# One kernel, attention and a mixture of experts: a new order of the attention's turn, with the sum of attention and x moved to VectorE

### What is the reference?

```python
# x: 16 x 128 x 256, ctx_512: 16 x 128 x 64 (keys and values at once: 8 heads of 8; 32 query heads of 8)
x = x + _L0_xattn_ref(_layernorm(x, axis=-1), ctx_512, ctx_512)
x = x + _L0_ffn_ref(_layernorm(x, axis=-1), L0_ffn_router_w, L0_ffn_gate_w, L0_ffn_up_w, L0_ffn_down_w)
...
# _L0_xattn_ref
scores = jnp.einsum('bkgsd,bktd->bkgst', qh, kh) * scale
attn = jax.nn.softmax(scores, axis=-1) / DROPOUT
out = jnp.einsum('bkgst,bktd->bkgsd', attn, vh)
...
# _L0_ffn_ref: 32 experts, inner width 96, the best 4 of each row
probs = jax.nn.softmax((x @ router_w.T).astype(jnp.float32), axis=-1)
rw, sel = jax.lax.top_k(probs, TOP_K)
rw = rw / jnp.sum(rw, axis=-1, keepdims=True)
...
w_tok = jnp.sum(jnp.where(sel == e, rw, 0.0), axis=-1)
h = jax.nn.silu(x @ gw.T) * (x @ uw.T)
acc = acc + w_tok[:, None] * (h @ dw.T)
```

### What was edited?

The order of small pieces within the turn is changed on all engines. On TensorE the fp32 pieces stand in three places of a turn rather than five: the transposes of the sums and the second sum of values (u=0), the other transposes of sums with the router's transposes (u=2), the router's logits with the first sum of values (u=5). The ranks are computed at u=7 of the turn of tile b-2 rather than at u=1 of the next. The PSUM banks of the query transposes and of the sums' transposes are assigned anew. VectorE does the sum of attention and x in every turn; it was GpSimd's but for the last tile. GpSimd makes the high part of the keys of chunks 1 to 3 and joins their parts, which was VectorE's. The first norm of chunk 1 moves from ahead of the pipeline into turn -1, that of chunk 3 from turn 3 to turn 1. ScalarE converts seven of the sixteen parts of the down weights in the last turns (four before), and 20 matmuls without a result stand in the last two turns where there were 14.

```diff
-DOWN_HIGH_AT = {(B, 7): range(0, 3), (B + 1, 2): range(3, 4)}
-BUSY_AT = {(B, 3): 3, (B, 4): 2, (B, 6): 2, (B + 1, 0): 3, (B + 1, 4): 2, (B + 1, 6): 3}
+DOWN_HIGH_AT = {(B, 4): range(0, 3), (B + 1, 4): range(3, 7)}
+BUSY_AT = {(B, 0): 3, (B, 2): 2, (B, 5): 4, (B, 7): 5, (B + 1, 2): 2, (B + 1, 5): 4}
...
-NORMS_AT = {0: 2, UNROLL - 1: 3}
+for turn, chunk in ((-1, 1), (0, 2), (1, 3)):
+    NORMS_AT.update({(turn, u): [(chunk, STATS[u])] for u in range(4)})
...
-        qt_ps = [ps[:, n, :] for n in (0, 1)]
+        qexp_ps = [ps[:, n, :] for n in (0, 1)]
+        qmax_ps, back_ps = ps[:, 1, :], ps[:, 0, :]
...
# TensorE
                     if u == 1:
                         do(queries_for_exp, b, 1)
-                        do(route_rank, b.plus(-3))
+                    if u == 2:
+                        do(transpose_sums, b.plus(-1), 1)
+                        do(route_transpose, b.plus(-2))
                     if u == 3:
                         do(queries_for_max, b.plus(2), 0)
-                        do(transpose_sums, b.plus(-1), 1)
-                    if u == 4:
-                        do(route_transpose, b.plus(-2))
                     if u == 5:
+                        do(route_logits, b.plus(-2))
                         do(sum_values, b, 0)
                     if u == 6:
                         do(queries_for_exp, b.plus(1), 0)
-                        do(route_logits, b.plus(-2))
+                    if u == 7:
+                        do(route_rank, b.plus(-2))
                         do(queries_for_max, b.plus(2), 1)
...
# VectorE
+            def add_attention(b):
+
+                dve.wait_ge(divide_v.sem, divide_v.at("att1", b))
+                alone(dve)
+                row = row_of(x2, b)
+                nc.vector.tensor_tensor(row, row, att[:, :], ALU.add).then_inc(x2_added, 1)
...
-                    if 0 <= b.k < B // UNROLL - 1 and u == 1:
-                        high_keys(b.k + 1)
-                    if 0 <= b.k < B // UNROLL - 1 and u == 6:
-                        join_parts(b.k + 1)
...
                     if u == 0:
-                        do(norm2, b2, "sq")
-                    if u == 1:
-                        do(norm2, b2, "corr")
-                        do(reciprocals, b1, 0)
-                        do(norm2, b2, "rstd")
-                        do(divide, b1, 0)
-                        do(norm2, b2, "shift")
                         do(places, b3, "at")
-                    if u == 2:
                         do(places, b3, "pos")
                         do(count, b3)
-                    if u == 4:
+                    if u == 1:
+                        do(reciprocals, b1, 0)
+                        do(divide, b1, 0)
+                    if u == 3:
                         do(reciprocals, b1, 1)
                         do(divide, b1, 1)
-                        if b1.k == B - 1:
-                            add_attention(dve, nc.vector, b1)
+                        do(add_attention, b1)
+                    if u == 5:
+                        do(norm2, b1, "stats")
                     if u == 6:
-                        do(norm2, b1, "stats")
                         do(norm2, b1, "aggr")
+                        do(choose, b2, "idx")
                         do(norm2, b1, "ve")
-                    if u == 7:
-                        do(choose, b2, "idx")
                         do(choose, b2, "hot")
                         do(keep_top, b2)
+                    if u == 7:
+                        for name in ("sq", "corr", "rstd", "shift"):
+                            do(norm2, b1, name)
...
-            for name in norm1_v.names[:-4]:
-                norm1(1, name)
             attention(dve, turn)
...
# GpSimd
+            def high_keys(c):
+
+                pool.wait_ge(k_in[c], 16)
+                pool.wait_ge(krows_v.sem, krows_v.at("rows", Idx(0, c - 1)))
+                nc.gpsimd.tensor_scalar(khigh[:, :], chunk_keys(c), cst[:, C_SPLIT:C_SPLIT + 1], None, ALU.mult).then_inc(krows_v.sem, 1)
+
+            def join_parts(c):
+
+                raw = chunk_keys(c)
+                pool.wait_ge(krows_v.sem, krows_v.at("low", Idx(0, c)))
+                nc.gpsimd.tensor_tensor(raw.bitcast(F32R), khigh[:, :].bitcast(F32), raw, ALU.add).then_inc(krows_v.sem, 1)
```

More of the change, by code:

```diff
@@ L59 @@
 DOWN_PARTS = 16
-DOWN_HIGH_AT = {(B, 7): range(0, 3), (B + 1, 2): range(3, 4)}
-BUSY_AT = {(B, 3): 3, (B, 4): 2, (B, 6): 2, (B + 1, 0): 3, (B + 1, 4): 2, (B + 1, 6): 3}
+DOWN_HIGH_AT = {(B, 4): range(0, 3), (B + 1, 4): range(3, 7)}
+BUSY_AT = {(B, 0): 3, (B, 2): 2, (B, 5): 4, (B, 7): 5, (B + 1, 2): 2, (B + 1, 5): 4}
 TABLE_FIRST = 13
-NORMS_AT = {0: 2, UNROLL - 1: 3}
+STATS, AGGRS, NEWTON = ("stats0", "stats1", "stats2", "stats3"), ("aggr0", "aggr1", "aggr2", "aggr3"), ("sq", "corr", "rstd", "shift")
+NORMS_AT = {}
+for turn, chunk in ((-1, 1), (0, 2), (1, 3)):
+    NORMS_AT.update({(turn, u): [(chunk, STATS[u])] for u in range(4)})
+    NORMS_AT[turn, 4] = [(chunk, name) for name in AGGRS]
+    NORMS_AT[turn, 5] = [(chunk, "ve")]
+    NORMS_AT[turn, 7] = [(chunk, name) for name in NEWTON]
 RESULTS_FROM = FIRST_PAGES + RING + TOP_K
@@ L340, in down_part @@
             return slice(k * n, (k + 1) * n)
[L342 to L346, removed]
         @block.sync
@@ L504, in _, with transpose_q @@
         def _(pe):
-            def transpose_q(b, q, done):
+            def transpose_q(b, q, to, done):
                 for g in range(G):
                     src = qrow[:, b.slot, q, g, :, :, :].rearrange("p j n d -> p (j n d)")
-                    last = nc.tensor.transpose(qt_ps[q][:, g * S:(g + 1) * S].bitcast(F32R), src, identr[:, :])
+                    last = nc.tensor.transpose(to[:, g * S:(g + 1) * S].bitcast(F32R), src, identr[:, :])
                 last.then_inc(done, 1)
             def queries_for_max(b, q):
[L513 to L516, removed]
+                if q == 0:
+                    pe.wait_ge(query_p.sem, query_p.at("blank", b))
+                if q:
+                    pe.wait_ge(qmax_copied, b.times(NQ, q))
+                elif live(b.plus(-2)):
+                    pe.wait_ge(qexp_copied, b.times(NQ, -NQ))
+                elif live(b.plus(-1)):
+                    pe.wait_ge(qmax_copied, b.times(NQ))
+                transpose_q(b, q, qmax_ps, qmax_t)
             def queries_for_exp(b, q):
                 pe.wait_ge(max_taken, b.times(KVH, G * (q + 1)))
[L520 to L524, removed]
+                if q:
+                    if live(b.plus(1)):
+                        pe.wait_ge(qmax_copied, b.times(NQ, 2 * NQ))
+                    else:
+                        pe.wait_ge(qexp_copied, b.times(NQ))
+                elif live(b.plus(-2)):
+                    pe.wait_ge(divide_v.sem, divide_v.at("att1", b.plus(-2)))
+                elif live(b.plus(-1)):
+                    pe.wait_ge(qexp_copied, b.times(NQ, 1 - NQ))
+                transpose_q(b, q, qexp_ps[q], qexp_t)
             def scores_for_max(b, u):
@@ L562, in transpose_sums @@
                 pe.wait_ge(sums_copied, b.times(NQ, q + 1))
-                if live(b.plus(1)):
-                    pe.wait_ge(qexp_copied, b.times(NQ, NQ + q + 1))
+                if q:
+                    pe.wait_ge(divide_v.sem, divide_v.at("att0", b))
+                elif live(b.plus(1)):
+                    pe.wait_ge(qexp_copied, b.times(NQ, NQ + 1))
+                else:
+                    pe.wait_ge(divide_v.sem, divide_v.at("att1", b.plus(-1)))
                 for g in range(G):
-                    last = nc.tensor.transpose(qt_ps[q][:, g * S:(g + 1) * S], otrans[:, q, g * S:(g + 1) * S], ident)
+                    last = nc.tensor.transpose(back_ps[:, g * S:(g + 1) * S], otrans[:, q, g * S:(g + 1) * S], ident)
                 last.then_inc(sums_back, 1)
@@ L625, in turn @@
                     if (b.k, u) in BUSY_AT:
-                        if (b.k, u) == (B, 3):
+                        if (b.k, u) == (B, 0):
                             pe.wait_ge(max_taken, KVH * B)
@@ L717, in _, with high_keys, join_parts @@
             nc.vector.memset(warm[:, 0, :], 0.0).then_inc(zeroed_v, 1)
[L719 to L731, removed]
+            def high_keys():
+                dve.wait_ge(k_in[0], 16)
+                nc.vector.tensor_copy(khigh[:, :], chunk_keys(0)).then_inc(krows_v.sem, 1)
+            def join_parts():
+                raw, high = chunk_keys(0)[:, NQ * S:], khigh[:, NQ * S:].bitcast(F32)
+                dve.wait_ge(krows_v.sem, krows_v.at("low", Idx(0, 0)))
+                nc.vector.scalar_tensor_tensor(raw.bitcast(F32R), high, cst[:, C_SPLIT:C_SPLIT + 1], raw,
                                                ALU.mult, ALU.add).then_inc(krows_v.sem, 1)
@@ L776, in norm1 @@
                     nc.vector.scalar_tensor_tensor(shift1[:, bs], mv1[:, bs, 0], -1.0, rstd1[:, bs], ALU.mult, ALU.mult).then_inc(inc, 1)
[L778 to L783, removed]
```

(56 more changed lines are left out.)

6 lines of the change are left out of this document (1 added, 5 removed).

### Where does the old version spend its time?

The page is one execution under the profiler, slowest core; times in us unless marked ns, Lnnn a source line. Parts: engine busy times, 40 slices in busy tenths (PEclk is TensorE's granted clock), DMA queues, the critical chain, the costliest instruction groups (busy, mean ns, idle before and its releaser), DMA issues.

```text
span 357.0 us, 10170 instructions
## 1 busy us (share of the span) xinstructions
PE 318.1 (89%) x2157; PEld 241.2 (68%) x2158; DVE 279.7 (78%) x1104; ACT 259.1 (73%) x705; POOL 213.7 (60%) x270
## 2 busy tenths in 40 slices
PE   0888988999999999999979979999999989989950
PEld 0654555566665666666545779999998978979940
DVE  7899999888888888888565677777657885877774
ACT  1458888798999999998856457777776765767840
POOL 1433323667766666665677137777776674776770
PEclk9999999999999999999995999999999998999995
DMA  7869811222676897611222546556677797677744
GB/s 245 209 174 316 285 31 45 79 91 88 204 204 207 241 315 228 207 50 61 78 77 108 146 137 186 182 183 194 208 223 223 257 283 249 207 234 217 215 130 139
DMA packets 45895, 63.84 MB, mean 179 GB/s; under 512 B 9619, under 2 KB 36382, under 8 KB 45856
## 3 DMA queue, kind: packets, MB, share of 16 engines
q1 hardware_dynamic: 37936, 46.07, 44.8%
q0 software_dynamic: 7632, 17.07, 13.0%
q10 hardware_dynamic: 288, 0.26, 0.2%
HBM read 37.93 MB, written 27.53 MB: 183 GB/s over the span
## 4 chain that ended last, share of the span: by engine, by line
PE 59%; DVE 12%; issue 11%; POOL 7%; DMA 7%; ACT 1%; POOLq 1%; DVEq 0%; SPq 0%; ACTq 0%
PE ps L672 13%; PE ps L534 9%; PE ps L557 7%; PE ps L544 6%; PE ps L666 5%; PE ps L509 4%; POOL slots L1294 4%; DVE qrow L788 4%; DMA results<-probs,dest 3%; PE ps L693 3%; PE ps L566 3%; PE ps L690 3%; PE ps L678 2%; PE ps L691 2%; DMA x<-x_in_dram 2%
## 5 line engine op out<-in xcount | busy, mean ns | idle before, releaser
L1346 POOL DMA_INDIRECT results<-probs,dest x95 | 100.2, 1055 | 49.3 <-issue 25.2
L788 DVE TENSOR_REDUCE qrow<-ps 128x4 fp32r<-128x512 f32 x128 | 86.1, 684 | 9.4 <-PE ps L534 8.6
L1294 POOL DMA_INDIRECT slots<-slotrow,pos x64 | 64.6, 1009 | 40.4 <-issue 23.7
L1142 ACT ACTIVATE probs<-ps 128x512 f32<-128x512 f32 x128 | 75.2, 601 | 7.0 <-PE ps L544 6.3
L672 PE MATMUL ps<-guw,probs 128*128 (+1 forms) x380 | 78.6, 330 | 0.0
L534 PE MATMUL ps<-scoring 128*128 128x512 f32 x128 | 59.7, 466 | 4.7 <-DVE qrow L788 3.6
L672 PEld LDWEIGHTS ps<-guw,probs 128*128 128x128 f32 x380 | 60.1, 192 | 0.2 <-ACT probs L1231 0.2
L544 PE MATMUL ps<-scoring 128*128 128x512 f32 x128 | 51.2, 402 | 0.0
L534 PEld LDWEIGHTS ps<-scoring 128*128 128x128 f32 x128 | 23.9, 187 | 38.5 <-DVE qrow L788 25.8
L1058 DVE TENSOR_TENSOR probs<-probs,ps 128x96 f32<-128x96 f32 x95 | 24.0, 253 | 31.0 <-ACT probs L1215 27.1
L1221 ACT COPY probs<-ps 128x256 f32<-128x256 f32 x95 | 35.3, 372 | 13.4 <-PE ps L693 7.9
(11 more groups left out here) (125 smaller groups left out, 623.1 us busy)
## 6 DMA issues: line engine op xcount, KB each, us to landing
krows<-slots SPq DMA_DIRECT2D x95, 132.0 KB
qrow<-results SPq DMA_DIRECT2D x15, 512.0 KB
guw<-gate_up SPq DMA_DIRECT2D x16, 384.0 KB
slots<-cst SPq DMA_DIRECT2D x4, 1056.0 KB, 10.3
dw<-down SPq DMA_DIRECT2D x8, 384.0 KB
krows<-ctx_k SPq DMA_DIRECT2D x4, 512.0 KB, 4.9
x<-x_in_dram SPq DMA_DIRECT2D x4, 512.0 KB, 5.9
xn<-x_by_group SPq DMA_DIRECT2D x16, 128.0 KB, 2.1
```

Source lines behind the costliest of these rows:

```text
L788: nc.vector.reduce_max(qrow[:, b.slot, q, g, :, 3, 0], max_ps[u % 2].rearrange("p (j t) -> p j t", t=S), AX).then_inc(max_taken, 1)
L1142: nc.scalar.activation(probs[:, h, :], exp_ps[h % 2], ACT.Exp, scale=SCALE).then_inc(exp_taken, 1)
L1294: nc.gpsimd.indirect_dma_start(slots, bass.IndirectOffsetOnAxis(pos[:, b.slot, k:k + 1], 0), slotrow[:, b.slot, :], None).then_inc(scatter ...
L1346: nc.gpsimd.indirect_dma_start(results, bass.IndirectOffsetOnAxis(dest[:, t.slot:t.slot + 1], 0), yout[:, t.slot, :], None, bounds_check=N ...
```

### How long did it take before?

| what | value |
|---|---|
| time, median of 3 runs | 357.05 us (356.07 to 357.33) |
| the profiled execution's own time | 358.88 us |
| its span in the profile | 357.0 us |
| TensorE matmul busy | 318.1 us (89%) |
| VectorE busy | 279.7 us (78%) |
| ScalarE busy | 259.1 us (73%) |
| GpSimd busy | 213.7 us (60%) |
| maxima on VectorE (L788), 128 of them | 86.1 us, 684 ns each |
| mean granted TensorE clock, share of full speed | 0.968 |

### What was predicted before the run?

The prediction took VectorE to set the pace in early turns and TensorE in later ones. From 357.05 us it subtracted 3 (early turns), 2.5 (later turns) and 1 (end of attention) to reach 350.5 us, range 345.5 to 357.

### Did it help?

The edit cost 6.3% of the run time.

The change made the kernel slower. Its median is 381.33 us (376.87 to 382.05, 4 runs) against 357.19 us of the kernel before in the same measurements; the ratio is 1.063, with a 95% interval of 1.053 to 1.074. The profiled execution took 382.05 us, its span is 380.2 us.

The account below looks back on a forecast made before the run.

Parts of the forecast that it names:

- In the early turns VectorE sets the pace, and 5.9 us of key work less give 3 us: Three key-splitting turns: moving cast and joining to GpSimd frees VectorE 1.96 us a turn; 3 us counted, as TensorE is close.
- Fewer changes between fp32 and fp32r save TensorE 0.25 to 0.4 us a turn: Later turns: joined groups save two changes, 0.22 us and some more; 3 to 5 us over some 12 turns if unhindered.
- The sum costs VectorE 0.4 us with a short wait, and VectorE has no more room than that: Sum of attention and x on VectorE: 6.4 us of work in 16 turns, with 2.4 us of 20 free.
- VectorE leaves little room, and for the late turns I count a gain of 2.5 us: Later turns: TensorE's saving is limited by VectorE's little room after taking the sum, so only 2.5 us is counted.
- The strongest way to the other side: Late turns: VectorE's sum, wait and small pieces delay maxima, costing TensorE net 0.4 us each; 359 us; slower by over 0.5%: 0.13.
- The end of the attention gives 1 us: End of the attention: the route's last steps come earlier and more down weights are ready, perhaps 1 us gained.

### Why was the prediction wrong?

I had forecast 350.5 us, faster; the kernel took 381.33 us against 357.19. The main cause is the new order of the turn on all engines, with its new PSUM banks: the middle turns took 11.0 us instead of 9.6, 14.1 us of the 23.2 us that the span grew. It is not the sum on VectorE: the kernel before with that sum on VectorE and its old order kept turns of 9.6 us. A second cause, of 7.0 us, is a wait for code where VectorE's loop jumps back, 3.5 and 1.3 us on VectorE, behind which TensorE's granted clock was 0.50 for 6 us: with 16 instructions that do nothing ahead of VectorE's work, wait and low clock were gone, and the changed kernel fell from 381.33 to 371.31 us.

Step by step:

- *In the early turns VectorE sets the pace, and 5.9 us of key work less give 3 us.* They gave nothing: tile 0 came 1.6 us later than before and tile 3 still 1.3 us. I had taken it that GpSimd would keep up because it had been busy 5.43 of 20 us, without a look at what its long instructions do to VectorE. In the changed kernel the keys took GpSimd 2.86, 1.20 and 2.37 us a chunk. A step of the norm beside the first of these took 1.02 us, where a free one takes 0.15, and another, beside GpSimd's low part of the queries, 0.68 us. TensorE waited 1.70 us for the maximum behind them, and its granted clock was then 0.50 from 29 to 32 us; in the kernel before it stayed at 1.00 (timeline of all engines):

```profile
24.27 0.68 DVE L779 TENSOR_TENSOR t<-seed 128x4 f32<-128x4 f32 x1
...
25.15 2.86 POOL L1271 TENSOR_SCALAR guw<-krows,cst 128x1024 fp32r<-128x1024 f32 x1
25.26 1.02 DVE L786 SCALAR_TENSOR_TENSOR rstd<-t,seed 128x4 f32<-128x4 f32 x1
...
27.14 0.50 PE L545 MATMUL ps<-scoring 128*128 128x512 f32 x1 [1.70 <-DVE qrow L794]
```

- *Fewer changes between fp32 and fp32r save TensorE 0.25 to 0.4 us a turn.* The size fits, by one turn's rows, and no run had the saving alone. In the changed kernel's turn from 128.27 to 139.30 us TensorE's matmuls start 1.03 us and 0.67 us later than usual at its two waits; without them the turn would be 9.33 us, 0.25 us under the 9.58 us that is the mean of before. By that it saved 0.25 us and waited 1.70 us.
- *The sum costs VectorE 0.4 us with a short wait, and VectorE has no more room than that.* The size was nearly right: 0.43 us and 0.25 us of wait. The weight given to it was wrong. In the old order, alone on VectorE, it made no turn longer. In the new one it lies in the closed chain of waits told next, yet giving it back to GpSimd left 10.8 of 11.0 us, as other waits took its place.
- *VectorE leaves little room, and for the late turns I count a gain of 2.5 us.* This is the step that failed; these turns lost 1.4 us each. I took the pace from the busiest engine, TensorE with 19.96 of 20 us, and asked only whether VectorE's total would still fit. The new order has three places where an engine waits in line for a result made late in the same turn, and while it waits it withholds what the other needs next. In the changed kernel's rows this is a ring, a chain of waits that closes on itself once a turn: VectorE has no wait for TensorE from the maximum of step 3 at 133.88 us to the end of the first division at 143.99 us, 10.1 us, of which 1.2 us is lost beside GpSimd and 0.7 us is the sum with its wait; only then TensorE may run the second transposes, which stand ahead of its scores for step 3, and VectorE waits 0.60 us for these, until 145.19 us. From 133.88 to 145.19 us is a turn of 11.3 us, though by busy time VectorE has 17.6 of 20 us.
- *The strongest way to the other side was VectorE's burst of small pieces, at 359 us.* The direction and part of the place were right: the four steps of the norm, put at the end of that burst, took 1.77 us instead of 0.56. The size was not, since neither GpSimd's effect on the steps nor the ring was in it.
- *The end of the attention gives 1 us.* It gave none: from tile 15 to the end 173.3 us against 173.2. (The kernel before had 15 matmuls without a result there, not 14.)
- The hole was no term of the forecast at all. VectorE's loop had grown from 252 to 268 instructions, and nothing in the rows of before could tell that it would then wait for code.

What stays open: which part of the new order must go to bring back 9.6 us. With TensorE's second transposes and ranks moved back the turn was 11.3 us, with the norm's steps and ScalarE's normalisation moved it was 11.0 us, with all of them 11.0 us. In the last, ScalarE's copy ahead of the router's logits, which stand ahead of the sums, was the wait that remained; the kernel with the logits back behind the sums wasn't run. Nor was there a kernel of the new order without the slow steps beside GpSimd: wherever the norm's last four steps were put, they took 1.2 to 1.8 us a turn, against 0.56 us in the old order. What they cost is open. So the new order and banks as a whole are shown to be the cause, by the old order with the sum on VectorE (9.6 us a turn) and the new order with the sum on GpSimd (10.8 us); the keys are excluded for the middle turns, as GpSimd has them in turns 0 to 2 alone. That several rings of nearly the same length hold the turn is read from the traces, and that breaking the last would free it is argued.

### What carries over to other kernels?

In a pipeline of in-order engines, check every piece that is moved for how old its input is at that point: a piece whose input was made a turn ago costs only its length, one whose input is made a few steps before, on a busy engine, makes the two work in turns, and the busy shares don't show it beforehand. When taking such a wait away brings nothing, look for the next one of the same length before dropping the theory. When a slow step is moved, look at all its neighbours: here the slowness went over to the step before it. And when a turn at a loop's jump is longer than its neighbours with "issue" as the reason, shift the code by some empty instructions: it costs one run and tells a matter of code from a matter of work.

### What did the runs show of the hardware that was not expected?

- Where VectorE's loop jumped back, VectorE stood 3.4 to 3.5 us in one piece with nothing to wait for but code, once in each of three kernels, and the turn grew by 4.7 to 7.0 us. It depended on the loop's place: gone with 16 instructions more ahead, there with 16 instructions more within.
- In all three, TensorE's granted clock was 0.50 (1.2 GHz) for 6 to 7 us behind that gap, and 1.00 again afterwards. So the stall was paid for a second time on TensorE.
- A VectorE instruction on one column took 0.72 us instead of 0.15 us beside GpSimd's 0.74 us low part. Beside GpSimd's 2.85 us split of the keys the first such step took 1.05 us and the next four 0.15 to 0.16 us, while the split ran on.
- Beside a scatter it went either way. In the kernel before such steps ran in 0.11 and 0.16 us within GpSimd's scatter of 126.08 to 127.04 us. In the changed kernel, within the scatter that began at 128.25 us and had the low part next in line, a step at 128.40 us took 0.15 us and the one at 128.58 us was held for 0.77 us, until the low part began. What decides it, no run here shows.
